# Experts' adapter down-projection: high and low weights in one 128-column operand

## The diff under test

The high and low parts of the experts' down weights lie in one operand `dn` of four blocks of 32 columns: hi, hi, hi, lo. Two matmuls per block of 128 features (`xe_hi` and `xe_lo` against all 128 columns) write rows 0 to 95 (high weights, three times) and rows 96 to 127 (low weights) of the bank, so that there are four matmuls for six. ScalarE copies rows 96 to 127 three times into `ad_sum`, VectorE adds rows 0 to 95, and the gelu reads the sum instead of the bank, one weight chunk later in ScalarE's order; VectorE splits its result after the next expert's first chunk. The low rows now also contain the product of the two low parts. The shared expert's adapter is as it was.

```diff
-        dn_hi = sb("dn_hi", [P, KD, 3, RANK], F32R, ffn)
-        dn_lo = sb("dn_lo", [P, KD, 3, RANK], F32R, ffn)
+        dn = sb("dn", [P, KD, 4, RANK], F32R, ffn)
+        ad_sum = sb("ad_sum", [AP3, SLOTS], F32, ffn)
...
-                a.activation(dn_hi[:, :, :, :], down_copies(), ACT.Copy).then_inc(ad_hi, 1)
+                a.activation(dn[:, :, 0:3, :], down_copies(), ACT.Copy).then_inc(ad_hi, 1)
...
+            def rest_copy(e):
+                eng.wait_ge(g1_full, (e + FIRST) * NG + NG)
+                for i in range(3):
+                    a.activation(ad_sum[RANK * i:RANK * i + RANK, :], ps[MH % 3][AP3:P, 0:SLOTS], ACT.Copy).then_inc(rest_copied, 1)
+
+            def adapter_gelu(e):
+                eng.wait_ge(rest_added, e + 1)
+                eng.wait_ge(h_split, (e + FIRST) * NG)
+                a.activation(h32[MH][0:AP3, 0:SLOTS], ad_sum[:, :], ACT.Gelu).then_inc(gelu_done, 1)
...
                 up_hi(e)
-                gelu_groups(body, range(6, NG), SLOTS, bexp[par])
+                gelu_groups(body, range(6, MH), SLOTS, bexp[par])
+                rest_copy(e)
                 if not first:
                     results(e - 1, 1 - par, sent)
                 if not last:
                     expert_hi(e + 1, 0)
+                adapter_gelu(e)
+                if not last:
                     expert_hi(e + 1, 1)
                     down_hi(e + 1)
                     rows_hi(e + 1, 1 - par)
...
+            def adapter_down(body):
+                eng.wait_ge(gelu_done, body * NG + MH - 2)
+                pairs = []
+                for k in range(KD):
+                    st = dn[:, k, :, :].rearrange("p a r -> p (a r)")
+                    pairs += [(st, xe_hi[:, k, :]), (st, xe_lo[:, k, :])]
+                mm(ps[MH % 3][:, 0:SLOTS], pairs).then_inc(g1_full, 1)
...
                 eng.wait_ge(ad_lo, 2 * e + 3)
-                half([MH])
+                adapter_down(body)
...
-                low(dn_lo[:, :, :, :], down_copies(), dn_hi[:, :, :, :]).then_inc(ad_lo, 1)
+                low(dn[:, :, 3, :], raw_ad[:, 0:KD * RANK].rearrange("p (k r) -> p k r", k=KD), dn[:, :, 0, :]).then_inc(ad_lo, 1)
...
                 up_low(e)
-                split_groups(body, range(6, NG), SLOTS)
+                split_groups(body, range(6, MH), SLOTS)
+                eng.wait_ge(rest_copied, 3 * e + 3)
+                v.tensor_tensor(ad_sum[:, :], ps[MH % 3][0:AP3, 0:SLOTS], ad_sum[:, :], ALU.add).then_inc(rest_added, 1)
                 if not last:
                     expert_low(e + 1, 0)
+                split_groups(body, [MH], SLOTS)
+                if not last:
                     down_low(e + 1)
                     expert_low(e + 1, 1)
                     rows_low(e + 1)
```

More of the change, by code:

```diff
@@ L250, in build_program @@
         ad_ld, ad_hi, ad_lo = sem("ad_ld"), sem("ad_hi"), sem("ad_lo")
+        rest_copied, rest_added = sem("rest_copied"), sem("rest_added")
         bias_ld = [sem(f"bias_ld{i}") for i in range(2)]
@@ L1198, in expert @@
                 body = e + FIRST
-                half = lambda ms: hidden(body, ms, SLOTS, ew_hi, ew_lo, dn_hi, dn_lo,
+                half = lambda ms: hidden(body, ms, SLOTS, ew_hi, ew_lo, None, None,
                                          lambda k: xe_hi[:, k, :], lambda k: xe_lo[:, k, :])
```

## The program it belongs to

```python
h = gelu(jnp.einsum('ecd,edf->ecf', buf, w1) + b1[:, None, :])        # d = 256, f = 1024
y = jnp.einsum('ecf,efd->ecd', h, w2) + b2[:, None, :]
a = jnp.einsum('ecr,erd->ecd', gelu(jnp.einsum('ecd,edr->ecr', buf, wd)), wu)   # r = 32
y = y + a
```

## Where the time went without the edit

| what | before |
|---|---|
| time, median of 3 runs | 290.56 us (289.97 to 290.87) |
| the profiled execution: its time / its span | 289.41 us / 287.6 us |
| TensorE matmul busy | 273.4 us, 95% |
| VectorE busy | 224.8 us, 78% |
| ScalarE busy | 188.9 us, 66% |
| GpSimd busy | 112.1 us, 39% |
| granted TensorE clock, mean | 0.997 |

### Profiler output for the unedited kernel

How to read it: one execution, slowest core, us unless ns; L and a number is a source line. 1 busy time by engine, 2 the same in 40 slices (tenths; PEclk the granted TensorE clock), 3 DMA queues, 4 the chain that set the end, 5 groups by cost and what they waited for, 6 DMA issues and landing times.

```text
span 287.6 us, 5998 instructions
## 1 busy us (share of the span) xinstructions
PE 273.4 (95%) x2042; PEld 265.1 (92%) x2042; DVE 224.8 (78%) x512; ACT 188.9 (66%) x391; POOL 112.1 (39%) x131
## 2 busy tenths in 40 slices
PE   7899999999999769999999999999999999999993
PEld 6888999999898669999999999999999999999992
DVE  2687797887899897989798695969779596928396
ACT  3788878969869354748384866849486775725270
POOL 2395764967667657600004040230404022044031
PEclk9999999999999999999999999999999999999998
DMA  7950349820202212260917547191934724011804
GB/s 223 353 215 2 110 145 324 309 93 0 73 3 91 94 37 76 69 220 2 291 73 220 170 133 266 34 320 52 265 120 154 249 64 128 3 32 44 268 26 146
DMA packets 27095, 39.53 MB, mean 137 GB/s; under 512 B 6671, under 2 KB 20518, under 8 KB 27072
## 3 DMA queue, kind: packets, MB, share of 16 engines
q1 hardware_dynamic: 24736, 35.10, 38.2%
q0 software_dynamic: 1920, 3.86, 3.9%
q10 hardware_dynamic: 416, 0.27, 0.3%
HBM read 29.58 MB, written 10.52 MB: 139 GB/s over the span
## 4 chain that ended last, share of the span: by engine, by line
PE 73%; DVE 12%; ACT 8%; issue 2%; DMA 2%; POOL 1%; SPq 0%; DVEq 0%; POOLq 0%
PE bank L861 67%; DVE h_lo L1271 4%; PE bank L1188 2%; DVE h_hi L1482 2%; PE bank L1174 2%; DMA raw<-in_attw 2%; DVE res L1578 1%; ACT xn L596 1%; ACT num L668 1%; ACT den L665 1%; PE bank L884 1%; PE bank L1227 1%; PE bank L992 1%; POOL o_lo L490 1%; DVE slot L1380 1%
## 5 line engine op out<-in xcount | busy, mean ns | idle before, releaser
L553 POOL DMA_INDIRECT ybuf<-yw,to_row x24 | 27.0, 1123 | 70.9 <-ACT yw L810 66.0
L1482 DVE CAST h_hi<-h 128x320 fp32r<-128x320 f32 (+1 forms) x96 | 30.4, 316 | 29.2 <-ACT h L690 28.9
L1271 DVE TENSOR_TENSOR h_lo<-h,h_hi 128x320 fp32r<-128x320 f32 (+1 forms) x96 | 47.5, 495 | 3.3
L861 PE MATMUL bank<-h_hi,ew_hi 128*128 128x320 f32 x128 | 40.7, 318 | 0.0
L861 PE MATMUL bank<-xe_hi,ew_hi 128*128 128x320 f32 x128 | 39.8, 311 | 0.0
L861 PE MATMUL bank<-xe_hi,ew_lo 128*128 128x320 f32 x128 | 39.6, 309 | 0.0
L861 PE MATMUL bank<-h_lo,ew_hi 128*128 128x320 f32 x128 | 39.6, 309 | 0.0
L861 PE MATMUL bank<-h_hi,ew_lo 128*128 128x320 f32 x128 | 39.6, 309 | 0.0
L861 PE MATMUL bank<-xe_lo,ew_hi 128*128 128x320 f32 x128 | 39.6, 309 | 0.0
L1271 DVE TENSOR_TENSOR ew_lo<-raw,ew_hi 128x1024 fp32r<-128x1024 f32 x32 | 39.0, 1221 | 0.2
L690 ACT ACTIVATE h<-bank,bexp 128x320 f32<-128x320 f32 x64 | 32.0, 529 | 8.9 <-PE bank L861 5.3
(11 more groups left out here) (213 smaller groups left out, 834.4 us busy)
## 6 DMA issues: line engine op xcount, KB each, us to landing
raw<-in_wch SPq DMA_DIRECT2D x36, 512.0 KB, 5.8
xbuf<-pre SPq DMA_DIRECT2D x1, 2580.0 KB, 12.0
ybuf<-pre SPq DMA_DIRECT2D x1, 2048.0 KB, 16.7
yk<-ybuf SPq DMA_DIRECT2D x4, 512.0 KB, 5.6
xg<-xbuf SPq DMA_DIRECT2D x8, 224.0 KB, 4.0
raw<-in_attw SPq DMA_DIRECT2D x6, 256.0 KB, 5.5
raw_ad<-in_adw SPq DMA_DIRECT2D x9, 160.0 KB
res<-in_x SPq DMA_DIRECT2D x4, 256.0 KB, 6.6
```

Of the source, the lines that this page charges most:

```text
L553: g.indirect_dma_start(out=ybuf, out_offset=bass.IndirectOffsetOnAxis(ap=idx, axis=0), in_=yw[par][0:n, j, :], in_offset=None, bounds_chec ...
L861: ins = pe.matmul(dst, w, m, start=start and n == 0, stop=stop and n == len(pairs) - 1)
L1271: return v.tensor_tensor(dst, src, hi, ALU.subtract)
L1482: v.tensor_copy(h_hi[:, m, 0:n], src[:, 0:n]).then_inc(h_hi_done, 1)
```

## A guess before measuring

The prediction took TensorE to bound the kernel in the experts. Its terms were 290.56 - 2.35 (matmuls removed) + 0.6 (lost between experts 0 and 1) = 288.8 us, taken as 288.7, range 287.9 to 290.2 us.

## Timing with the edit

Run time went down by 0.5%.

| what | before | after |
|---|---|---|
| time, median of 9 runs each | 290.27 us (289.39 to 290.87) | 288.64 us (287.66 to 289.81) |
| ratio, 95% interval | | 0.995 (0.9928 to 0.9972) |
| the profiled execution: its time / its span | 289.41 / 287.6 us | 289.81 / 288.0 us |
| granted clock, mean | 0.997 | 0.987 |
| TensorE matmuls counted | 2042 | 2026 |

What follows compares the result with a forecast made beforehand.

Steps and rivals of the forecast that it cites:

- TensorE bounds the experts at 0.147 us per matmul, 16 fewer are 2.35 us.: TensorE in the experts: it issues without a gap, so two adapter matmuls fewer per expert save 2.35 us in all.
- The wider operand should not cost.: TensorE's adapter matmuls: 128 columns for 96 add no time, as the chain mixes both widths at one pace.
- VectorE comes about 0.35 us later.: VectorE in each expert: a sum near 0.48 us, with a smaller low split, delays its last work by about 0.35 us.
- The boundary between experts 0 and 1 has no room, 0.6 us of the gain is lost there.: Start of expert 1: 0.35 us later instead of 0.29 us earlier, so 0.6 us of the gain is lost.
- In the steady state hardly anything is left, but no wait of size.: Later expert boundaries: 0.66 us of slack, nearly used by TensorE 0.29 us earlier and VectorE about 0.35 us later.
- Slower if the hops hold VectorE up by 1 us per expert.: Seven expert boundaries: each waits some 0.65 us, periods grow about 0.35 us, giving 293 us; chance of over 0.3% slower 0.07.
- the branch: The slower case: engine hops delay VectorE by 1 us per expert, adding 7 x 0.35 us, to 293 us.

## Review

### Why the prediction was right

The kernel got 1.63 us faster (290.27 to 288.64 us; ratio 0.995, 0.9928 to 0.9972), where 1.85 us was forecast. The main cause is that TensorE has 16 matmuls less: in the experts of the kernel before it is never idle (its matmuls cover all of the 113.0 us from 144 to 257 us), and with the matmuls alone changed, and neither copies nor sum, the experts' stretch (from TensorE's first matmul of expert 0 to its first up matmul of expert 7) fell from 130.70 to 128.34 us, 2.36 us for 16 matmuls, which is 0.147 us each. The changed kernel keeps 1.72 of these 2.36 us. The other 0.64 is given back by VectorE's sum, which delays `xe_lo`, the low part of the next expert's rows, with which TensorE starts that expert: with `xe_lo` alone moved ahead in VectorE's order, 0.54 us came back (128.44 us).

- **"TensorE bounds the experts at 0.147 us per matmul, 16 fewer are 2.35 us."** Right, with luck in the last digit: experts 1 to 7 gave 2.13 us (0.30 each for 0.29), and expert 0, which VectorE holds up, 0.23 us. The size came from the pace of the chain (7.93 us for 54), not from the 0.31 us that a matmul's record shows, which would have said 4.96 us.
- **"The wider operand should not cost."** Right. The weight load grew from 0.16 to 0.19 us, but 52 matmuls of the first layer still took 7.62 us, 0.147 each. The Trainium skill, "TensorE: Matmul & The Clock Gate", section "Back-to-back issue gap", says that the spacing of matmuls is set by the load and the matmul together, in a pipeline. This trace agrees insofar as matmuls with records of 0.31 us followed each other every 0.147 us, with a load of either width.
- **"VectorE comes about 0.35 us later."** Nearly right. From the start of expert 5 to the start of `xe_lo` it went from 14.83 us (207.93 to 222.76) to 15.15 us between 209.10 and 224.25: 0.32 us. The sum takes 0.40 us of VectorE's time (204.29 to 204.69) and the low split gave back 0.12 (0.26 us before, 221.36 to 221.62, and 0.14 after, 206.69 to 206.83).
- **"The boundary between experts 0 and 1 has no room, 0.6 us of the gain is lost there."** Right place, term too large. Expert 0 grew by 0.16 us instead of shrinking by 0.29, a loss of 0.45 us. Two things make the difference to the 0.35 us of growth that was forecast: counted from TensorE's second matmul of expert 0, `xe_lo` came 0.27 us later (14.57 us before, 126.13 to 140.70; 14.84 us after), and in the trace of before that second matmul itself came 0.11 us late (0.25 us behind the first, for 0.14 after), which its expert 0 contains. Putting `xe_lo` ahead of VectorE's second weight chunk brought expert 0 from 16.10 to 15.56 us, so the growth was all VectorE's. The kernel before had no room there either: its second matmul of expert 1 came 0.25 us behind the first (141.82 to 142.07), and 0.15 us behind it in the experts after that.
- **"In the steady state hardly anything is left, but no wait of size."** This step put the later waits at nothing, and they were not: experts 4, 5 and 6 took some 0.08 us longer each (16.28 or 16.29 for 16.20 us), 0.2 us in all. The slack was read too large. It was counted to the next expert's weight load, 0.66 us behind the end of `xe_lo`; the first matmul came 0.80 us behind it, and a hand-over needs 0.24 us of that, so the room was 0.56 us. VectorE 0.32 us later and TensorE 0.31 us earlier use 0.63 us, 0.07 more than there was. The two errors, 0.15 us too much at expert 0 and 0.2 too little later, have opposite signs, and it is luck that the stretch came out at 1.72 us less against the 1.75 us that the forecast's terms add up to.
- **"Slower if the hops hold VectorE up by 1 us per expert."** They did not. In expert 4 the copies end at 202.11 us and VectorE gets to the sum at 204.29, and the gelu (204.81 to 205.28) is over before VectorE needs it at 205.83; only in the last expert, which has no chunk to fill the time, did VectorE wait 0.54 us for the gelu, and that expert was no longer for it (15.33 us to the up matmuls, 15.32 without copies and sum). The price of the branch was somewhat low, by the same slack: with 0.40 us more for VectorE (the sum made twice) it is 0.72 us later, for which the forecast's terms (0.72 + 0.29 - 0.66 of wait, less the 0.29 gained) give experts 0.06 us longer than before; they were 0.16 us longer (16.67 for 16.51 us). The stretch grew by 2.62 us over the changed kernel's, and the time was back at 290.33 us.
- ScalarE's 9.3 us of added work (188.9 to 198.2 us) cost nothing that these runs show: with six matmuls kept and copies and sum added the kernel took 289.47 us, ratio 0.9986 (0.9954 to 1.0018), and its experts kept their 16.50 us. ScalarE's idle time ahead of the output's evacuation fell from 22.8 to 17.0 us.

What the change leaves on the table is an order, not an amount of work: with `xe_lo` one place earlier the stretch is 128.44 us, 0.54 us less. In whole times that is 288.21 against 288.64 us, which their intervals (0.991 to 0.9964 and 0.9928 to 0.9972) cannot tell apart; the trace's periods can.

### What to carry to other kernels

When the bounding engine is never idle, price removed instructions by their pace in the chain, not by the length of their records, and then look at every hand-over for the slack of the operand that comes last: a helper engine that is busy 79% of the span can have 0.56 us left at one hand-over and none at another. Measure that slack to the first instruction of the bounding engine, and take off the interval that the same kind of hand-over has where the engine really waits (0.24 us here). Work for a helper is free until that slack is gone and costs one to one behind it. Before adding to such an engine, put what the bounding engine needs first ahead of what it needs later in the helper's fixed order.

### What the runs showed of the hardware

- A copy of 32 x 320 from PSUM took ScalarE 432 ns, as much as the gelu of 96 x 320 from PSUM before (433 ns); the same gelu read from SBUF took 472 ns. The three copies took 1.3 us for a third of the rows each: 32 partitions took as long as 96 here, and copying one strip three times cost nearly three whole evacuations.
- A short wait of TensorE hardly shows as idle time, as the records of its matmuls overlap. It shows in the record of the matmul behind it, 0.39 to 0.42 us for 0.31, and in the distance to the next one, 0.22 to 0.25 us for 0.15. With the sum made twice, all of experts 1 to 7 started so, and the profile gave a wait for `xe_lo` at four of these starts. From the end of VectorE's `xe_lo` to the matmul that had waited for it, 0.22 to 0.25 us passed at experts 1 to 6, which run in the loop, and 0.06 us at expert 7 with the sum made twice (243.72 to 243.78); why the two differ is not shown.
- Runs of one kernel scatter by more than the effect (287.66 to 289.81 us after), and a part of it is TensorE's clock ahead of the experts. In the trace of after it was granted 0.53 of full speed between 107.0 and 110.2 us; in the trace of before it was 1.00 from 106 to 116 us (windows: us, busy of PE, PEld, DVE, ACT, POOL, clock, DMA share, GB/s). Before:

```profile
106.00:116.00 10.00, 9.70 (x86) 9.47 (x87) 8.28 (x40) 4.25 (x7) 6.18 (x6) 1.00 0.19 64
```

After:

```profile
107.00:110.20 3.20, 3.10 (x16) 2.89 (x17) 2.92 (x13) 1.58 (x3) 1.46 (x2) 0.53 0.01 3
```

Matmuls of 256 columns came every 0.21 us at first (107.10, 107.32, 107.53) and every 0.12 us behind it (111.20, 111.31, 111.43): the lower and the upper of the two levels, 1.2 and 2.4 GHz. In both traces TensorE had just waited 2.2 us for `xt_lo`; in one the clock fell, in the other it held. In the experts, where TensorE has no gaps of that size, it was 1.00 in both. The start of expert 0 lies between 125.55 and 128.02 us in the six traces, in code that is the same for TensorE, so a change of 1.7 us is read from its own stretch and not from two spans.
